# Attention with a longer output lag and row sums by way of DRAM, and the 1/std column made on VectorE, in one transformer layer

### What is the reference?

```python
def _L0_attn_ref(x, wq, bq, wk, bk, wv, bv, wo, bo):
    H, HKV, D, HID = 16, 4, 128, 2048
...
    scores = jnp.einsum('bqhgd,bkhd->bhgqk', q, k) * scale
    scores = jnp.where(causal, jnp.float32(-1000000000.0), scores)
    weights = jax.nn.softmax(scores, axis=-1)
    out = jnp.einsum('bhgqk,bkhd->bqhgd', weights, v)
...
    return out @ wo + bo
...
x = x + _L0_attn_ref(_layernorm(x, axis=-1), ...)   # x: (2, 4096, 2048) float32
x = x + _L0_ffn_ref(_layernorm(x, axis=-1), ...)    # top 2 of 8 LoRA experts, F = 7168
```

### What does the change do?

Two parts. In the K and V stage, the column `rtok` is made on VectorE: the 1/std row, which stands on all partitions, is multiplied by an identity in four blocks and summed along the row. GpSimd's loads are issued in their order of use with waits in between, so that few are under way at a time, instead of all at once. In the attention, the output matmuls come three pairs behind, the buffers of exponentials grow from six to ten, the row sums are taken after every sixth pair, the six pairs with masks are put in another order (the two without a tile of block A first), and the others are reordered so that block B comes before the selected block. The two norm matmuls of a query head go together into a score slot at pair 6 rather than into the queries' own bank. The four spreading matmuls, the split and ScalarE's Ln and Exp are gone: the row sums are copied, sent to DRAM, read back with 32 values on each of 32 partitions, added and inverted on VectorE, sent to DRAM and broadcast back, four transfers for each head. At the end of the last head, four tiles of the output projection rather than two are begun before it is scaled. The first four residual tiles now go to the last four `ev` buffers, since the others' space is in use by the attention, and the fifth residual load (`xo_load(4)`) is issued after the last head is scaled rather than with the first four. ScalarE's `combine` is gone and not shown.

```diff
-NPB = 6
+NPB = 10
+LAG = 3
+NRB = 6
...
+        pairs = [diag[4], diag[5]] + diag[0:4]
         for v in range(3):
             for t in (0, 2):
+                kt = (2 + v) * 4 + t
+                pairs.append(dict(tiles=[(kt + u, 'B', 512 * u, 512, 0, 'B', 1) for u in range(2)], lo=0, hi=1024))
+            for t in (0, 2):
                 kt = (5 + v) * 4 + t
-                pairs.append(dict(tiles=[(kt + u, v, 512 * u, 512, 0, 'V', 2 + v) for u in range(2)],
-                                  lo=0, hi=1024, mask=None))
-            for t in (0, 2):
-                kt = (2 + v) * 4 + t
-                pairs.append(dict(tiles=[(kt + u, 'B', 512 * u, 512, 0, 'B', 1) for u in range(2)],
-                                  lo=0, hi=1024, mask=None))
+                pairs.append(dict(tiles=[(kt + u, v, 512 * u, 512, 0, v, 2 + v) for u in range(2)], lo=0, hi=1024))
         NPR = len(pairs)
         NMK = 6
-        NRD = NPR // 2
-        o_ends = {3: 'A', 7: 0, 11: 1, 15: 2, 17: 'B'}
+        NRD = NPR // NRB
+        o_last = {5: 'A', 9: 0, 13: 1, 15: 'B', 17: 2}
+        o_first = {0: 'B', 2: 'A', 8: 0, 12: 1, 16: 2}
+        QA = {2: (0, 2), 3: (2, 4), 4: (4, 7), 5: (7, 10), 6: (10, 13), 7: (13, 16)}
+        QB = {9: (0, 2), 10: (2, 4), 11: (4, 6), 12: (6, 8), 13: (8, 10), 14: (10, 11), 15: (11, 13), 16: (13, 15), 17: (15, 16)}
         q_bank = {(0, 0): pb[7], (0, 1): pb[4], (1, 0): pb[5], (1, 1): pb[6]}
-        QA = {3: (0, 3), 4: (3, 5), 5: (5, 7), 6: (7, 9), 7: (9, 11), 8: (11, 13), 9: (13, 16)}
-        QB = {12: (0, 3), 13: (3, 6), 14: (6, 9), 15: (9, 12), 16: (12, 14), 17: (14, 16)}
+        JN = 6
 
         def s_slot(h, j):
-            return (h * NPR + j + (h - 1 if h and j <= 3 else h)) % 2
-
-        def c_slot(h):
-            return ((h + 1) * NPR + (4 if h + 1 < NH else 0) + h) % 2
+            return (h * NPR + j + h + (1 if j > JN and h + 1 < NH else 0)) % 2
+
+        def n_slot(g):
+            return ((g - 1) * NPR + JN + 1 + g - 1) % 2 if g else 1
...
+        def o_bank(m):
+            return (pb[7], pb[0], pb[1], pb[2])[m] if m < 4 else pb[7 if m % 2 == 0 else 4]
...
-            def q_norm(g, half):
-                e.wait_ge(S['q_out'], 2 * (2 * g + half) + 2)
-                mm(q_bank.get((g, half), b_q)[:, 0:512], onb_sb, csq, True, True).then_inc(S['qn_pe'], 1)
+            def q_norm(g):
+                e.wait_ge(S['q_out'], 4 * g + 4)
+                if g:
+                    e.wait_ge(S['exp'], (g - 1) * NPR + JN)
+                else:
+                    e.wait_ge(S['k_out'], 4 * NCK)
+                for u in range(2):
+                    i = mm(b_s[n_slot(g)][:, u * 512:(u + 1) * 512], onb_sb, csq[:, u * 512:(u + 1) * 512], True, True)
+                i.then_inc(S['qn_pe'], 1)
...
-                if j % 2 == 1:
-                    row_sums(h, j // 2)
+                if j % NRB == NRB - 1:
+                    row_sums(h, j // NRB)
 
             def row_sums(h, rnd):
                 if rnd == 0:
                     if h:
-                        e.wait_ge(S['l_split'], 2 * h)
+                        e.wait_ge(S['l_sb'], h)
                     else:
                         e.wait_ge(S['q_out'], 7)
-                for jj in (2 * rnd, 2 * rnd + 1):
-                    ps = p_sb[(h * NPR + jj) % NPB]
-                    for u, (kt, src, off, cols, q0, _, sel) in enumerate(pairs[jj]['tiles']):
-                        g = 2 * (jj % 2) + u
-                        i = mm(b_l[32 * g:32 * g + 32, q0:q0 + cols], lsel_sb[:, 32 * sel:32 * sel + 32],
-                               ps[:, off:off + cols], rnd == 0, rnd == NRD - 1)
+                for t in range(2 * NRB):
+                    jj, u, g = rnd * NRB + t // 2, t % 2, t % 4
+                    kt, _, off, cols, q0, _, sel = pairs[jj]['tiles'][u]
+                    i = mm(b_l[32 * g:32 * g + 32, q0:q0 + cols], lsel_sb[:, 32 * sel:32 * sel + 32],
+                           p_sb[(h * NPR + jj) % NPB][:, off:off + cols],
+                           rnd == 0 and t < 4, rnd == NRD - 1 and t >= 2 * NRB - 4)
                 i.then_inc(S['l_pe'], 1)
-
-            def combine(h):
-                r = c_slot(h)
-                e.wait_ge(S['exp'], (h + 1) * NPR + 3 if h + 1 < NH else NH * NPR - 1)
-                e.wait_ge(S['l_split'], 2 * h + 2)
-                for u in range(2):
-                    mm(b_s[r][:, u * 512:(u + 1) * 512], lab_sb[:, u * 128:(u + 1) * 128], lhi, True, False)
-                    i = mm(b_s[r][:, u * 512:(u + 1) * 512], lab_sb[:, u * 128:(u + 1) * 128], llo, False, True)
-                i.then_inc(S['comb'], 1)
...
-                    if j >= 2:
-                        outputs(h, j - 2)
+                    if j >= LAG:
+                        outputs(h, j - LAG)
                     elif h:
-                        outputs(h - 1, NPR - 2 + j)
-                    if h and j == 3:
-                        combine(h - 1)
+                        outputs(h - 1, NPR - LAG + j)
+                    if j == JN and h + 1 < NH:
+                        q_norm(h + 1)
+            outputs(NH - 1, NPR - 3)
+            o_mm(0, 0, 6)
             outputs(NH - 1, NPR - 2)
             outputs(NH - 1, NPR - 1)
-            o_mm(0, 0, NH - 1)
-            combine(NH - 1)
-            o_mm(1, 0, NH - 1)
+            o_mm(0, 6, NH - 1)
+            for m in range(1, 4):
+                o_mm(m, 0, NH - 1)
...
-                e.wait_ge(S[f'tL{j % 2}'], 16 * (j // 2 + 1))
-                e.wait_ge(S['dCon'], d_consts)
+                e.wait_ge(S['rtok'], 2 * j + 2)
                 e.scalar_tensor_tensor(V_sb[:, n * 512:(n + 1) * 512], c_v[sub % 2][:, 0:512],
                                        rtok[j % 2][:, sub:sub + 1], bvr_sb, op0=ALU.mult, op1=ALU.add).then_inc(S['v_out'], 1)
+
+            def std_column(j):
+                if j >= 2:
+                    e.wait_ge(S['v_out'], 4 * (j - 1))
+                else:
+                    e.wait_ge(S['dCon'], d_consts)
+                e.wait_ge(S['rs'], 3 * j + 3)
+                e.tensor_tensor(dg_sb.rearrange('p (t n) -> p t n', t=4), ln_rows(j).rearrange('p (t n) -> p t n', t=4),
+                                idb_sb.rearrange('p (o n) -> p o n', o=1).to_broadcast([128, 4, 128]),
+                                op=ALU.mult).then_inc(S['rtok'], 1)
+                e.wait_ge(S['rtok'], 2 * j + 1)
+                e.reduce_sum(rtok[j % 2], dg_sb.rearrange('p (t n) -> p t n', t=4), axis=AXX).then_inc(S['rtok'], 1)
...
-            def l_split(h):
+            def l_copy(h):
                 e.wait_ge(S['l_pe'], (h + 1) * NRD)
                 if h:
-                    e.wait_ge(S['comb'], h)
-                e.tensor_copy(lhi, b_l[:, 0:512]).then_inc(S['l_split'], 1)
-                e.wait_ge(S['l_split'], 2 * h + 1)
-                e.tensor_tensor(llo, b_l[:, 0:512], lhi, op=ALU.subtract).then_inc(S['l_split'], 1)
+                    e.wait_ge(S['dL'], 16 * h)
+                e.tensor_copy(l_sb, b_l[:, 0:512]).then_inc(S['l_sb'], 1)
+
+            def l_recip(h):
+                e.wait_ge(S['dT'], 16 * (h + 1))
+                if h:
+                    e.wait_ge(S['dI'], 16 * h)
+                e.reduce_sum(lr_sb, lt_sb.rearrange('p (g c) -> p c g', g=4), axis=AXX).then_inc(S['l_rec'], 1)
+                e.wait_ge(S['l_rec'], 2 * h + 1)
+                e.reciprocal(lr_sb, lr_sb).then_inc(S['l_rec'], 1)
 
             def normalise(h):
-                e.wait_ge(S['rl'], 2 * h + 2)
+                e.wait_ge(S['dB'], 16 * (h + 1))
...
+                    if j == 4 and h:
+                        l_copy(h - 1)
+                    if j == JN and h + 1 < NH:
+                        q_norm(h + 1)
+                    if j == 8 and g < NH:
                         q_evac(g, 0)
-                    if g < NH and j == 17:
-                        q_evac(g, 1)
-                    if h + 1 < NH and j == 2:
+                    if j == 9:
+                        o_evac(h, 'A')
+                    if j == 9 and h + 1 < NH:
                         q_bound(h + 1)
-                        q_select(h + 1)
-                    if h and j == 1:
-                        l_split(h - 1)
-                    if h and j == 4:
+                    if 9 <= j < 12 and h + 1 < NH:
+                        q_select(h + 1, j - 9)
+                    if j == 10 and h:
+                        l_recip(h - 1)
+                    if j == 13:
+                        o_evac(h, 0)
+                    if j == 16 and h:
                         normalise(h - 1)
...
-            def combine(h):
-                e.wait_ge(S['comb'], h + 1)
-                if h:
-                    e.wait_ge(S['norm'], h)
-                act(rl_sb, b_s[c_slot(h)][:, 0:1024], AF.Ln).then_inc(S['rl'], 1)
-                e.wait_ge(S['rl'], 2 * h + 1)
-                act(rl_sb, rl_sb, AF.Exp, scale=-1.0).then_inc(S['rl'], 1)
...
+            for p in range(3):
```

(194 more changed lines are left out.)

120 lines of the change are left out of this document (44 added, 76 removed).

### Where does the old version spend its time?

The page is one execution under the profiler, slowest core; times in us unless marked ns, Lnnn a source line. Parts: engine busy times, 40 slices in busy tenths (PEclk is TensorE's granted clock), DMA queues, the critical chain, the costliest instruction groups (busy, mean ns, idle before and its releaser), DMA issues.

```text
span 2503.6 us, 31818 instructions; the slowest of 8 cores (2495.2 to 2503.6 us)
## 1 busy us (share of the span) xinstructions
PE 2357.3 (94%) x11348; PEld 1018.7 (41%) x11348; DVE 823.8 (33%) x1503; ACT 625.1 (25%) x788; POOL 78.3 (3%) x148
## 2 busy tenths in 40 slices
PE   5599998888888889999999999999999999999999
PEld 2234433333333334444444444444444444444444
DVE  3142245554545314433333333111233333333111
ACT  3144426666666523211111111000011111110000
POOL 1000000000000000000000000000000000000000
PEclk9799999999999989999999999999999999999999
DMA  9503211011133573042234432877244322443863
GB/s 159 93 13 64 43 17 18 18 18 18 18 72 60 101 182 114 9 95 57 48 74 80 80 59 36 168 165 177 61 80 80 61 53 50 78 76 64 182 156 92
DMA packets 58343, 193.44 MB, mean 77 GB/s; under 512 B 11304, under 2 KB 15912, under 8 KB 50000
## 3 DMA queue, kind: packets, MB, share of 16 engines
q0 software_dynamic: 23808, 139.99, 31.7%
q1 hardware_dynamic: 34384, 51.41, 6.6%
HBM read 306.18 MB, written 25.18 MB: 132 GB/s over the span
## 4 chain that ended last, share of the span: by engine, by line
PE 84%; DVE 5%; DMA 4%; issue 3%; ACT 3%; DVEq 0%; SPq 0%; ACTq 0%; POOL 0%; POOLq 0%
PE pq L336 84%; DMA gl_rtok<-rst_d 2%; ACT wc_p L1209 2%; DMA dw_ev<-xo_oc 1%; DVE wc_qv L933 1%; DMA wkv_wk<-wk_h 1%; DVE wc_q L900 0%; DVE wc_qv L929 0%; DVE wc_acc L965 0%; DVE wc_lhi L974 0%; DVE wc_csq L905 0%; DVE wc_p L946 0%; DVE gl_qmx L909 0%; ACT gl_qmx L1209 0%; ACT wc_rl L1209 0%
## 5 line engine op out<-in xcount | busy, mean ns | idle before, releaser
L336 PE MATMUL pq<-dv_xln,dw_wsl 128*128 128x512 bf16 x3584 | 810.1, 379 | 0.1
L336 PEld LDWEIGHTS pq<-dv_xln,dw_wsl 128*128 128x128 bf16 x3584 | 350.2, 98 | 424.4 <-issue 3.5
L1209 ACT ACTIVATE ds_s<-pq 128x512 bf16<-128x512 f32 x224 | 122.2, 595 | 1132.0 <-PE pq L336 1132.0
L336 PE MATMUL pq<-dx_x2s,dw_wsl 128*128 128x512 bf16 x1792 | 390.4, 379 | 1.7 <-DVE ds_x L1144 1.4
L1209 ACT ACTIVATE wc_p<-pq,gl_nb 128x1024 bf16<-128x1024 f32 (+4 forms) x288 | 293.8, 1041 | 134.3 <-PE pq L336 132.7
L1144 DVE TENSOR_TENSOR ds_x<-ds_s,pq 128x512 bf16<-128x512 bf16 x108 | 74.3, 688 | 650.5 <-PE pq L336 639.2
L336 PEld LDWEIGHTS pq<-dx_x2s,dw_wsl 128*128 128x128 bf16 x1792 | 175.0, 98 | 214.2 <-issue 4.1
L336 PE MATMUL pq<-wc_p,pp_V 128*128 128x512 bf16 (+3 forms) x576 | 163.0, 365 | 17.9 <-DVE wc_p L946 11.1
L336 PE MATMUL pq<-dp_c,dw_wsl 128*128 128x512 bf16 x512 | 149.5, 379 | 1.7 <-DVE dp_d L1102 1.7
L1175 DVE TENSOR_TENSOR dx_stg<-pq,dx_stg 128x512 f32<-128x512 f32 x64 | 41.5, 687 | 331.3 <-PE pq L336 305.3
L336 PE MATMUL pq<-pp_xlnown,wc_wq 128*128 128x512 bf16 x512 | 142.8, 383 | 0.0
(11 more groups left out here) (164 smaller groups left out, 1635.5 us busy)
## 6 DMA issues: line engine op xcount, KB each, us to landing
dw_wsl<-w_h POOLq DMA_DIRECT2D x56, 1216.0 KB, 9.3
dw_wsl<-w2b_h POOLq DMA_DIRECT2D x16, 960.0 KB, 10.4
dw_wsl<-w2a_h POOLq DMA_DIRECT2D x16, 896.0 KB, 8.8
wa_xr<-x_tiles POOLq DMA_DIRECT2D x6, 2048.0 KB, 41.4
wc_wq<-wq_h POOLq DMA_DIRECT2D x16, 512.0 KB, 5.1
dw_ev<-xo_oc SPq DMA_DIRECT2D x32, 256.0 KB, 3.6
wo_w<-wo_h POOLq DMA_DIRECT2D x16, 512.0 KB, 13.8
xres_d<-dw_ev SPq DMA_DIRECT2D x32, 256.0 KB, 2.8
```

The lines of the kernel that those rows point to most:

```text
L336: return e.matmul(out, w, x, start=start, stop=stop, skip_group_check=True)
L1209: return e.activation(out=out, in_=src, func=func, **kw)
```

### How long did it take before?

| | before |
|---|---|
| time, median of 3 runs | 2507.53 us (2505.83 to 2507.74) |
| profiled execution, its own time | 2505.11 us |
| span of the profiled core (core 1) | 2503.6 us |
| spans of the eight cores | 2495.2 to 2503.6 us |
| mean granted TensorE clock | 0.985 to 0.989 of full speed |
| TensorE matmul (PE) busy | 2357.3 us, 94% |
| VectorE (DVE) busy | 823.8 us, 33% |
| ScalarE (ACT) busy | 625.1 us, 25% |
| chain that ended last | 84% PE |

### What was expected?

TensorE was taken to bound the kernel, busy all the time from 1,150 us, so only its earlier idle time could be won: 37 + 45 - 9 = 73 us, so 2434 us. No range was given; the strongest rival said 2515 us.

### What happened to the run time?

The edit saved 3.2% of the run time.

| | before | after |
|---|---|---|
| time, median | 2506.68 us (2504.86 to 2507.74) | 2420.64 us (2417.92 to 2449.99) |
| ratio | | 0.9684, 95% interval 0.9609 to 0.9759 |
| span of the profiled core (core 1 in both) | 2503.6 us | 2421.1 us |
| PE busy | 2357.3 us | 2322.5 us |
| ACT busy | 625.1 us | 595.0 us |

The kernel is 86 us faster, 3.2%; 2434 us were forecast. The interval is wide because one run of the four took 2449.99 us, the other three 2417.92 to 2422.6 us. In a few runs of the experiments the cores of one die had a lower clock and the time was up to 2837.73 us; the ratios leave these runs out.

A forecast was written before the change was run, and what follows sets the result against it.

The forecast's parts named there:

- the K and V stage: K and V stage: the column's wait and low-clock loss both go, with shorter waits for constants; 37 us gained.
- the heads: Attention heads: 31 us of idle time and 14 us of spreading matmuls go; together 45 us gained.
- the end of the attention: Output projection: residual wait stays, one tile earlier, and the last head's sums need four transfers in a row; 9 us charged.
- TensorE's wait for the 2 KB column: K and V stage: TensorE's 26.5 us idle in one piece goes, since two VectorE instructions replace the transfer.
- the clock: K and V stage, 60 to 120 us: granted clock of 0.67 to 0.71 costs 9 us, which goes.
- the constants: K and V stage: shorter waits for constants raise the gain from 36 to 37 us.
- the idle time: 14 heads with query matmuls: TensorE idles about 51 us, of which 60% goes, 31 us.
- the wait for the norm of the queries: Heads: most of TensorE's idle time, 40.0 us over 30 times; the norm now has a head's time to spare.
- The way by DRAM: Heads: row sums sent through DRAM save 64 spreading matmuls at 0.215 us each, giving 14 us.
- should be hidden: Heads: the four transfers of a head, taken with pairs between them, were expected to be hidden.
- the rival of the prediction: Heads: transfers fall behind query and output weights, stalling VectorE and TensorE 5 us for each of 16 heads; 2515 us, no chance given.
- the residual tile behind the FFN weights: Output projection: a residual tile's 34.8 us wait behind the FFN weights stays and comes one tile earlier.

### Why was the prediction right, and where its terms were off?

The forecast was 2434 us, the time 2421 us. Its mechanism was right: the change fills TensorE's idle time in the K and V stage and in the heads, and gives a little back at the end of the attention. Its sizes were not: the K and V stage was put 6 us too high, the heads 18 us too low and the end of the attention 2 us too low, and inside the heads one part was too small and another was lost. That the total came within 13 us is in part luck.

**The main cause.** The 86 us come from TensorE's idle time and its work inside the 16 attention heads, which gave 63 us between the reading of the first and of the last head's row sums, and from the K and V stage, which gave 31; the end of the attention took 11 back. A head with query matmuls went from 31.1 to 25.0 us. Here are four such heads of before and four of after (length, PE, PEld, DVE, ACT, POOL, PEclk, DMA, GB/s):

```profile
407.41:531.84 124.43, 109.38 (x585) 42.22 (x585) 63.60 (x132) 83.08 (x89) 2.12 (x4) 1.00 0.10 18
```

```profile
455.23:555.35 100.12, 99.14 (x568) 42.28 (x569) 64.06 (x129) 75.54 (x81) 2.12 (x4) 1.00 0.22 44
```

TensorE's idle time fell from 3.8 to 0.2 us for each head, and its busy time from 27.3 to 24.8.

**The K and V stage: 37 us forecast, 31 found in the trace, 25 in the time of that part alone.** The forecast was 26.5 us for TensorE's wait for the 2 KB column, 9 us for the clock and 1 us for the constants. The wait did go. The waits for loads are about what they were (16.5 us for constants and K weights before, 15.3 after), and so are those ahead of the first V matmul (11.0 before, 13.3 after). The term that was mis-sized is the clock. It was worked out by taking the mean granted clock of 30 us stretches (0.67 and 0.71) for the 29.3 us of work in them, but that mean counts idle time too, and much of the low clock lay in it. In stretches of 2.5 and 5 us the clock of before reads so:

| stretch of before | TensorE busy | granted clock |
|---|---|---|
| 65 to 70 us | 5.0 us | 0.51 |
| 70 to 75 us | 5.0 us | 1.00 |
| 85 to 100 us | 0 us | 0.50 |
| 100 to 107.5 us | 5.7 us | 0.50 |
| 107.5 to 120 us | 12.5 us | 1.00 |

Summed so over 60 to 120 us, the low clock cost before 5.7 us and after 3.7 us (an estimate from these stretches), so it gave back 2 us and not 9. The first piece, from 65 to 70 us, lies ahead of the wait for the column: it follows the idle 11 us ahead of the first V matmul, and after, with 13.3 us idle there, still has a clock of 0.50 from 60 to 65 us and 0.60 from 65 to 70.

**The heads: 45 us forecast, 63 found.** Of the idle time 60% was said to go, 31 us, and 93% went. The wait for the norm of the queries was rightly named as the largest, but putting the norm matmuls in a score slot was worth only 27 us alone, since waits for evacuating block B's bank (20.3 us) and for the exponentials (14.8 us) took its place. The rest needs the other edits: with outputs two pairs behind in place of three the new kernel took 8 us more, with the row sums in nine short bursts 10 us more. That second one the prediction did not see at all: a burst of narrow matmuls costs TensorE something by its ends, 3.6 us a head in nine bursts against 2.5 in three. The Trainium skill, "TensorEngine Tiling (Array Packing)", section "Key Properties", says that changing the tiling mode drains the array. The figures fit that, 1.1 us for six bursts fewer, but no run parts a drain from other causes. What is left of the 86 us, after 25 and 27 and 8 and 10 and the row sums' 0, is some 16 us. This sum mixes parts added to the old kernel with parts taken out of the new one, so it is a rough estimate. That the rest belongs to the new order of the pairs, which lets block B end two pairs before the last block does, was argued from the waits for its bank and not run alone.

**The way by DRAM: counted at 14 us, worth nothing.** The four spreading matmuls and what goes with them were priced low: a head takes 25.0 us with the transfers and 27.0 with the matmuls back in, 2 us where 0.9 was counted. The step that failed is that the transfers "should be hidden". Undisturbed, the four transfers of a head are hidden; while GpSimd's queue brings 4 MB of output weights they are not:

```profile
695.59 6.36 DMA lrow_d<-wc_l
702.08 9.60 DMA wc_lt<-lrow_d
...
712.71 4.91 DMA linv_d<-wc_lr
717.75 5.05 DMA wc_rl<-linv_d
```

VectorE works in order, waits for the scale of the head before and so evacuates no accumulator, and TensorE stops; from 688.35 to 724.25 us it is busy for 22.7 of 35.9 us at a clock of 0.86. The stop costs clock too: TensorE is idle from 708 to 713 us, and the granted clock is 0.50 from 713 to 718 us and 0.71 from 718 to 723. By stretches of 2.5 us the low clock costs some 5 us from 688 to 750 us (an estimate), and nothing in the new kernel with the old combination. Two heads of after are 33.0 and 38.2 us apart, where that kernel has 27.0 and 23.8. With the old combination put back in the new kernel the time was 2417.15 us, 3.5 us less than with the transfers; its ratio to before, 0.9647, lies inside the interval of after. On the old kernel the transfers alone made it 20 us slower. So the rival of the prediction, transfers behind weights and TensorE behind VectorE, was real, but in two heads and behind the last one, not in sixteen: beside the queries' weights, loaded 512 KB at a time, the heads stayed 25.0 to 25.6 us apart.

**The end of the attention: 9 us forecast, 11 found.** The last head's transfers took 14 us in a row, and the residual tile behind the FFN weights still 35.8 us against 34.8. With the old combination in the new kernel the tile lands 8.5 us sooner after the last sums are read. This was sized well. The Trainium skill, "DMA: Bandwidth & Descriptors", section "Queues, rings and completion order", says that each DMA engine takes turns between the queues packet by packet. The trace agrees for the small ones: 16 KB that land 1.7 us after their issue on quiet engines take 9.6 us, from 702.1 to 711.7 us, while the DMA engines are full until 713 us. The small transfer is held up, and still lands before the large ones are through. The 2 KB column, made of single values, took 43.8 us and landed only when the loads of GpSimd's queue were through (the share of the DMA engines is 1.05 from 90 to 95 us, 0.41 to 100 us and 0.00 behind it).

### What carries over to other kernels?

A wait that is removed can be replaced by the next one in line: look at what the waiting engine would have met next (here the evacuation of block B's bank and the exponentials, 20.3 and 14.8 us behind a wait of 40.0) before the whole wait is booked as gain. A clock term is read in stretches so short that the engine is either busy or idle in them: the mean of a long stretch made 9 us of what was 5.7, of which 2 came back. An edit's worth depends on the others: the way by DRAM lost 20 us in the old pipeline and nothing that can be told in the new. A round trip through DRAM that is hidden in a steady stretch is not hidden where another queue moves megabytes; price it there, with the clock that the stop costs, and check each such place in the trace. Collect narrow matmuls into few long bursts.

### What did the runs show of the hardware that was not expected?

- A small transfer of SyncE's queue took 5 to 10 us instead of 1.3 to 2 us for as long as GpSimd's queue was moving 3 to 4 MB, whether it read SBUF or DRAM, wrote 4 KB or 16 KB. The 512 KB broadcast at 717.75 us took 5.05 us, but by then those loads were through, so no row shows what it takes beside them.
- Behind a stop of TensorE its granted clock was at the lower level while it worked again: 0.51 from 65 to 70 us and 0.50 from 100 to 107.5 us in before, 0.50 from 713 to 718 us in after.
- 36 narrow matmuls of a head cost 3.6 us of TensorE in nine bursts and 2.5 us in three.
